# A transformer layer on eight cores: another order for the first token tiles, and a later place for the FFN weight sums

## The diff under test

The planned times of normalising and transposing are shifted for tiles 0 to 2, the weight sum's matmul is asked for 4.5 us later in the plan, and ScalarE runs one Ln into a scratch value at its start, with the counts of its semaphore raised by one.

```diff
@@ ln_tile
         self.put(self.act, t0 + 5.3, "lnr", i)
         if i < 8:
-            self.put(self.vec, t0 + 5.8, "lnm", i)
+            lag = 6.2 if i < 3 else 0.0
+            self.put(self.vec, t0 + lag + 5.8, "lnm", i)
             for p in (0, 1):
-                self.put(self.vec, t0 + 5.9 + 0.1 * p, "lnx", i, p)
-                self.put(self.act, t0 + 6.0 + 0.1 * p, "lnx", i, p + 2)
+                self.put(self.vec, t0 + lag + 5.9 + 0.1 * p, "lnx", i, p)
+                self.put(self.act, t0 + lag + 6.0 + 0.1 * p, "lnx", i, p + 2)
         else:
+            lag = 0.0
...
-        self.later(t0 + 8.0 if i < 8 else t0 + 18.0, "lntr", i, 0)
-        self.later(t0 + 9.2 if i < 8 else t0 + 21.0, "lntr", i, 1)
+        self.later(t0 + (lag * 0.9 + 8.0 if i < 8 else 18.0), "lntr", i, 0)
+        self.later(t0 + (lag * 0.9 + 9.2 if i < 8 else 21.0), "lntr", i, 1)
@@ unit_begin
             if b == 1:
-                self.later(t + 8.0, "ssum", tile + 1)
+                self.later(t + 12.5, "ssum", tile + 1)
@@ scalar_program
         ac.wait_ge(s["cm"], 4)
+        ac.activation(self.LK[:, :], self.EPSC[:, :], AF.Ln).then_inc(s["lk"], 1)
@@ scalar_key_bound
         ac.wait_ge(s["mkr"], 8 * H + g + 1)
+        ac.wait_ge(s["lk"], 8 * H + g + 1)
...
-        ac.wait_ge(s["lk"], 8 * H + g + 1)
+        ac.wait_ge(s["lk"], 8 * H + g + 2)
```

## The computation

```python
x = x + attn(layernorm(x), Wq, Wk, Wv, Wo, cos, sin)   # 32 heads, 8 KV heads, RoPE, causal
h = layernorm(x)
out = h @ W.T + bias
xa = einsum('bsd,erd->ebsr', h, A)                     # 16 adapters of rank 16
upd = einsum('ebsr,eor,e->bso', xa, Bf, coeffs * scales)
x = x + out + upd
```

## Where the time went without the edit

| quantity | value |
|---|---|
| time, median of 3 runs | 3938.05 us (lowest 3937.83) |
| profiled execution: time, span | 3939.02 us, 3937.5 us |
| spans of the cores | 3921.6 to 3937.5 us |
| busy: PE, DVE, ACT | 3824.6 (97%), 2378.5 (60%), 1295.8 us (33%) |
| 0 to 54 us: PE busy, mean granted clock | 13.68 us, 0.87 |
| 54 to 103 us (two windows of 11 and 38 us): PE busy | 10.51 and 24.97 us |
| 200 to 1400 us: PE busy, clock | 1193.90 of 1200 us, 1.00 |
| 1400 to 1900 us: PE busy, clock | 477.83 of 500 us, 0.98 |

### Profiler output for the unedited kernel

The page is one execution under the profiler, slowest core; times in us unless marked ns, Lnnn a source line. Parts: engine busy times, 40 slices in busy tenths (PEclk is TensorE's granted clock), DMA queues, the critical chain, the costliest instruction groups (busy, mean ns, idle before and its releaser), DMA issues.

```text
span 3937.5 us, 58628 instructions; the slowest of 8 cores (3921.6 to 3937.5 us)
## 1 busy us (share of the span) xinstructions
PE 3824.6 (97%) x18424; PEld 1775.0 (45%) x18424; DVE 2378.5 (60%) x3859; ACT 1295.8 (33%) x1920; POOL 156.5 (4%) x298
## 2 busy tenths in 40 slices
PE   4999999999999999999999999999999999999999
PEld 3444444444444444444444444444443444444444
DVE  6567676774332487777488888888885332323232
ACT  5344444443111111111056666665564111100000
POOL 0000000000000000000000000000000000000000
PEclk8999999999999999999999999999999999999999
DMA  7433333334666676666522323232223666666664
GB/s 215 73 68 70 70 63 67 70 70 113 150 150 152 156 168 156 169 174 155 108 54 49 60 44 60 49 60 44 49 54 90 155 154 151 140 128 147 151 149 118
DMA packets 124091, 425.46 MB, mean 108 GB/s; under 512 B 14080, under 2 KB 22416, under 8 KB 92560
## 3 DMA queue, kind: packets, MB, share of 16 engines
q0 software_dynamic: 42336, 243.39, 35.1%
q1 hardware_dynamic: 81456, 178.33, 13.4%
HBM read 593.72 MB, written 71.30 MB: 169 GB/s over the span
## 4 chain that ended last, share of the span: by engine, by line
PE 88%; DVE 6%; issue 3%; DMA 2%; ACT 1%; DVEq 0%; SPq 0%; ACTq 0%
PE PS L733 73%; PE PS L801 5%; PE PS L782 5%; DVE ER L1153 2%; DVE BST L929 1%; PE PS L818 1%; DMA RC<-xprime 1%; DMA RB<-x_tm 1%; DVE ACC L1086 1%; PE PS L809 1%; ACT ER L1328 1%; PE PS L740 1%; PE PS L739 1%; PE PS L843 0%; DVE OC L1184 0%
## 5 line engine op out<-in xcount | busy, mean ns | idle before, releaser
L733 PE MATMUL PS<-RB,WS 128*128 128x512 bf16 x7296 | 1728.9, 379 | 0.3 <-DVE TT L1110 0.3
L733 PE MATMUL PS<-RA,WS 128*128 128x512 bf16 x7296 | 1688.3, 381 | 4.8 <-ACT RA L1265 4.3
L733 PEld LDWEIGHTS PS<-RA,WS 128*128 128x128 bf16 x7296 | 715.5, 99 | 841.6 <-issue 24.9
L733 PEld LDWEIGHTS PS<-RB,WS 128*128 128x128 bf16 x7296 | 709.8, 98 | 829.6 <-issue 2.6
L1328 ACT ACTIVATE ER<-PS,NEGB 128x1024 bf16<-128x1024 f32 (+2 forms) x640 | 623.4, 983 | 397.5 <-PE PS L782 373.4
L1110 DVE TENSOR_TENSOR TT<-PS,KV 128x512 f32<-128x512 f32 x128 | 88.6, 692 | 500.4 <-PE PS L733 500.2
L801 PE MATMUL PS<-ER,KV 128*128 128x512 bf16 (+3 forms) x1280 | 339.7, 347 | 13.4 <-ACT ER L1328 6.3
L782 PE MATMUL PS<-X,KV 128*128 128x512 bf16 (+3 forms) x1280 | 340.4, 348 | 11.7 <-ACT ER L1328 11.7
L1184 DVE SCALAR_TENSOR_TENSOR OC<-X,STAB,PS 128x512 f32<-128x512 f32 x128 | 95.4, 746 | 387.9 <-PE PS L740 385.1
L1086 DVE TENSOR_TENSOR ACC<-ACC,ER 128x512 f32<-128x512 f32 x384 | 265.3, 691 | 64.5 <-ACT ER L1328 50.4
L671 POOL DMA_DIRECT2D WS<-wt x228 | 121.3, 532 | 3732.1 <-PE PS L733 2745.5
(11 more groups left out here) (91 smaller groups left out, 2178.0 us busy)
## 6 DMA issues: line engine op xcount, KB each, us to landing
WS<-wt POOLq DMA_DIRECT2D x228, 1024.0 KB, 9.0
KV<-x_b SPq DMA_DIRECT2D x128, 256.0 KB, 5.3
xprime<-TT SPq DMA_DIRECT2D x128, 256.0 KB, 5.7
RC<-xprime SPq DMA_DIRECT2D x128, 256.0 KB, 6.5
out_b<-TT SPq DMA_DIRECT2D x128, 256.0 KB, 5.7
RB<-x_tm SPq DMA_DIRECT2D x8, 2048.0 KB, 30.7
KV<-x_tm SPq DMA_DIRECT2D x8, 2048.0 KB, 12.8
ER<-bft POOLq DMA_DIRECT2D x64, 64.0 KB, 9.7
```

Of the source, the lines that this page charges most:

```text
L733: mm = pe.matmul(out, self.WS[:, w % 3, kc, :], self.col(src, kc, b), start=(kc == 0), stop=(kc == NKC - 1 and t < FFN))
```

## A guess before measuring

TensorE was taken as saturated nearly everywhere, but waiting in two stretches, the start and the FFN's first half, where time passes straight to the end. Sum: 3938 + 6 - 18 - 5 = 3921 us, range 3910 to 3934.

## Measured

The kernel now needs 0.5% less time.

The changed kernel takes 3919.54 us (median of 6 runs, lowest 3917.26) against 3938.05 us before. The ratio is 0.995, 95% interval 0.9932 to 0.9968: about 19 us faster, within 2%. (In one of these six executions, and in three of the six taken of the kernel before, the cores of one die got a lower clock and the time was longer: 3938.05 us is the median of the other three, and the ratios here go by such undisturbed executions.)

The account below looks back on a forecast made before the run.

Parts of the forecast that it names:

- a loss of 6 us at the start: Start: the first dense matmul moves from 54.5 to about 60.3 us, all of it reaching the end: +6 us.
- a gain of 18 us in waits: FFN, first half: the sum's matmul, asked for 4.5 us later, loses most of its 22.2 us of fold waits: -18 us.
- 5 us from the clock: FFN, first half: some matmuls after stalls ran at a lower granted clock, mean 0.98; estimated gain -5 us more.
- VectorE has room for a fold that starts later: FFN, first half: next fold starts up to 2.8 us later; VectorE has room except around the second token half's statistics.
- remaining waits for the fold: FFN, first half: 4 us of the 22.2 us that the sum's matmul waited for the fold is left.
- The reason named: Start: ScalarE normalises tile 3 until 52.5 us, ahead of tile 2's copies until 56.2; tile 3's copy ends at 60.2.
- The early table load: Start, on ScalarE: saves nothing, since ScalarE waits for tiles then.

## Looking back

### Why the prediction landed where it did

The main cause of the measured outcome is the later weight sum in the FFN of the first token half. TensorE runs its work in order, and the small matmul that sums a folded weight tile stood ahead of the dense matmuls before VectorE could finish the fold (VectorE's partial sum of a weight tile, which this matmul completes). Moving that matmul 4.5 us further on, and nothing else, took the kernel from about 3938.7 to 3914.85 us. The new order of the first token tiles takes part of it back: 3919.54 us with both.

The forecast was 3921 us, from a loss of 6 us at the start, a gain of 18 us in waits and 5 us from the clock. The total was met within 2 us, and that is partly luck, since the errors of the parts offset each other. On the slowest core of each trace, the first attention matmul came 5.1 us later (142.97 us before, 148.04 us in the changed kernel), where the forecast had 6. From there to the first attention matmul of the second token half the changed kernel was 25.3 us shorter (1827.25 and 1801.99 us), where the forecast had 23: the waits gave 15 us of it and not 18, and what came on top was 10 us and not 5. After that it was 1.4 us longer, for which the forecast had nothing.

*The waits for the fold.* Forecast: 22.2 us fall to about 4 us. Measured on the slowest core: 22.2 us in 11 waits to 4.2 us in 6. For this wait the term was right. The prediction also said that VectorE has room for a fold that starts later. That was not quite so: VectorE stood for 25.0 us before folds, until the late sum had read the one buffer, and TensorE waited 2.9 us for PSUM banks that VectorE had yet to read. The forecast put this wait at nothing, and so TensorE's waits fell by 15.1 us in all. With the later sum and a second buffer for the fold that wait was gone, and the kernel took 3908.96 us instead of 3914.85 us. So sharing the buffer cost about 6 us, of which the forecast had left 4 us as remaining waits for the fold.

*What the waits cost beyond their length.* Forecast: 5 us. This is the term that was mis-sized: it measured 8 to 10 us. The later sum alone brought 24 us, while the waits fell by 15.8 us net (22.2 to 3.6 us, less 2.8 us of new ones), so about 8 us came on top; in the changed kernel it was 10 us, as said above. How a wait goes on costing is seen in the kernel before, after a wait of 3.73 us that ended at 1636.2 us. First the sum's matmul with that wait in brackets, then TensorE's weight loads (start us, us, engine, line):

```profile
1636.24 0.35 PE L860 MATMUL PS<-ONE,ER 128*128 128x1 f32 x2 [3.73 <-DVE ER L1153]
```

```profile
1636.21 0.30 PEld L860 LDWEIGHTS PS<-ONE,ER 128*128 128x128 f32 x2 [4.19 <-issue]
1636.35 0.64 PEld L733 LDWEIGHTS PS<-RA,WS 128*128 128x128 bf16 x4
1637.17 0.15 PEld L733 LDWEIGHTS PS<-RA,WS 128*128 128x128 bf16 x1 [0.18 <-issue]
1637.60 0.15 PEld L733 LDWEIGHTS PS<-RA,WS 128*128 128x128 bf16 x1 [0.28 <-issue]
1638.03 0.15 PEld L733 LDWEIGHTS PS<-RA,WS 128*128 128x128 bf16 x1 [0.27 <-issue]
```

The windows around it (window, length, then the busy time of PE, PEld, DVE, ACT and POOL, the granted clock, DMA share, GB/s):

```profile
1636.50:1641.00 4.50, 4.50 (x21) 1.95 (x22) 4.15 (x4) 0.16 (x1) 0.00 (x0) 0.62 1.04 177
1641.00:1646.00 5.00, 5.00 (x45) 3.00 (x43) 0.99 (x1) 3.36 (x2) 0.00 (x0) 1.00 1.03 276
```

The first loads follow each other every 0.2 us. From about 1637.2 us each weight load starts 0.43 us after the last, until the granted clock is 1.00 again from 1641 us on: a mean of 0.62 in between, so mostly the level of 1.2 GHz. Each such matmul costs 0.21 us more, some 2 us in all after this one wait. The Trainium skill, page "TensorE: Matmul & The Clock Gate", section "Wait — 56ns, not 53.3ns?", gives a start-to-start time of 426.7 ns at the lower level and 215.7 ns at the upper for a matmul of 512 columns; the rows agree, with 0.43 us. The mean clock of 0.98 over 500 us looked small, and it was read as 5 us. Yet 0.02 of 500 us is 10 us, and the five windows of 100 us in it have 1.00, 0.97, 0.98, 0.95 and 0.98, which is 12 us, less what of it falls into the waits themselves. The worth of these waits was about one and a half times their length. The same came out where each fold read only half of its weight tile and the sum's matmul kept its old place: the waits for the fold fell by 20.7 us, to 1.5 us, and the time by 29.8 us.

*Which core counts.* The forecast read one core, the slowest. Before, four cores waited 19.6 to 22.2 us for the fold and had spans of 3932.9 to 3937.5 us, the other four 14.7 to 16.2 us with 3921.6 to 3927.9 us. In the changed kernel all eight wait 2.4 to 4.2 us. The time is that of the slowest core, so the gain is that of the four that waited longest. Reading the slowest core was the right choice. Why the cores fell into two groups was not tried.

*The start.* Forecast: the first dense matmul moves from 54.5 to 60.3 us, and all 6 us reach the end. Measured: 57.9 to 59.3 us. The reason named, that tile 3's normalising gets ahead of tile 2's copies on ScalarE, holds only in part. With these copies put first again the matmul still came at 56.7 to 58.5 us, at a median of 57.5 us against 58.8 us, so this order accounts for about 1.3 us of the delay. The forecast had tile 2's own normalising behind tile 3's statistics in its times, but charged the delay to ScalarE's order. That move, from 38.5 to 43.8 us, is what is left to make up the rest, which is read from the rows and was not tried alone. Nor does the whole delay reach the end. With the new order of the first tiles, the first attention matmul came 2 to 7 us later than the median before (141.7 us), and how much later went with the granted clock from 100 to 110 us. On the eight cores, in two traces, with 0.50 there it came at 146.3 to 148.5 us; on the eight with 0.73 to 0.82 it came at 143.3 to 144.3 us. Here are two cores in the stretches 100 to 110 and 110 to 120 us (same columns). Core 0 of the changed kernel, first attention matmul at 148.0 us:

```profile
100.00:110.00 10.00, 6.50 (x39) 4.35 (x40) 1.93 (x4) 6.26 (x5) 0.00 (x0) 0.50 0.01 2
110.00:120.00 10.00, 10.00 (x42) 4.27 (x41) 2.56 (x4) 0.00 (x0) 0.53 (x1) 0.86 0.03 5
```

Core 2 with the new order of the first tiles alone, first attention matmul at 144.1 us:

```profile
100.00:110.00 10.00, 7.68 (x40) 4.04 (x38) 0.84 (x2) 3.63 (x2) 0.00 (x0) 0.75 0.00 0
110.00:120.00 10.00, 10.00 (x48) 4.57 (x47) 2.76 (x4) 0.63 (x1) 0.53 (x1) 1.00 0.36 55
```

Core 0 was also the less busy of the two, but two cores of the second kernel with the same 7.84 us of busy time from 100 to 110 us, at 0.50 and 0.82, still lie 3.1 us apart (146.42 and 143.33 us). What decides between the two clocks was not tried.

In time, the later sum alone took 3914.85 us and both changes together 3919.54 us, which puts the start's price at 4.7 us. The new order alone measured about 3 us over the kernel before; its interval (0.9968 to 1.0024) holds one execution of 3985.81 us of the kernel before and doesn't separate this from none. The slowest core of that trace had its first attention matmul at 144.0 us, that of the changed kernel at 148.0 us.

*The early table load.* Forecast: no gain. ScalarE's table load moved from 17.18 us to 1.60 us and took 1.28 us at both places, while the chain of waits up to 31 us hung on the transfers of the tiles. No run tried it by itself. The Trainium skill, page "ScalarE: Activation LUTs", section "What ACT_TABLE_LOAD costs", states about 1283 ns for such a load; the trace agrees.

### What to carry to other kernels

Where an engine that is nearly full takes its work in order, a small instruction placed just before its input is ready stops everything behind it; ask for it later, and give its input a second buffer, so that the producer isn't stopped in turn (here 24 us, and 6 us more for the buffer). Price a wait of several us on TensorE from the rows behind it and not by its length alone, and read it on the slowest core. When one stage is moved ahead of another on one engine, follow what the second stage feeds: here statistics came 1.6 us earlier and the copies that gate the first matmul 4.8 us later.

### What was not expected of the hardware

The clock's answer to the wait came late: after 3.73 us of waiting that ended at 1636.2 us, the first few matmuls ran at the upper level, and the lower level followed about 1 us later and lasted to about 1641 us. And the same program, on cores with the same work, came out with 15.9 us between the fastest and the slowest span in the kernel before and 11.3 us with the new order of the first tiles alone, both with the long waits for the fold; with 8.8 us in the changed kernel, 7.1 us with the later sum alone, and 7.3 us where the later sum had its second buffer.
